# A feed-forward / attention / feed-forward layer: the score bound of the first head pair by chunk, and part of the stage between feed-forward and attention beside the first attention core

### Which function is being tuned?

```python
def reference(x, Q_w, Q_b, K_w, K_b, V_w, V_b, O_w, O_b, U1, V1, b1, U2, V2, b2):
    def attn(x):                       # 16 heads of 64, causal
        q = einsum('bqm,hmd->bqhd', x, Q_w) + Q_b     # k, v alike
        scores = softmax(where(causal, -1e5, einsum('bqhd,bkhd->bhqk', q, k) / 8))
        return einsum('bqhd,hdm->bqm', einsum('bhqk,bkhd->bqhd', scores, v), O_w) + O_b
    def ffn(x):                        # 1024 -> rank 256 -> 4096 -> rank 256 -> 1024
        return gelu(x @ U1 @ V1 + b1) @ U2 @ V2 + b2
    x = x + 0.5 * ffn(layernorm(x))
    x = x + attn(layernorm(x))
    return x + 0.5 * ffn(layernorm(x))
```

### What was edited?

The bridge becomes a generator whose TensorE work is drawn in between the core steps of the first pair. The first pair's score bound is made for each chunk c from the norms of Q in chunk c and of K in chunks 0 to c (`bound0`, `bound0_root`, `bound0_out`), so the core steps of a chunk need only the projections up to that chunk. The Q and K projections of chunks 0 and 1, and the first V projections, go into the third and fourth feed-forward blocks. The diff, cut to its core (left out: buffers that move, and the banks and buffers now handed to the projections and norms as arguments; each of four means has its own buffer):

```diff
     def ln2_tile(c, m, b):
         t = ffn_v2(F1, c, m, b)
         if m % 2:
-            q = ACT if c == NCH - 1 else POOL
-            L.setdefault(("s2", c), []).append(ln_square(q, m // 2, x[:, c], t, L["sqf"], sq))
+            def square():
+                q = ACT if c == NCH - 1 else POOL
+                L.setdefault(("s2", c), []).append(ln_square(q, m // 2, x[:, c], t, L["sqf"], sq))
+            if c == NCH - 1:
+                soon(1500, square)
+            else:
+                square()
     def ln2_stat(c, b):
...
-    def ln2_scale(c, m, q=DVE):
+    def ln2_scale(c, m, q=DVE, slot=1):
         q.need(L["r2", c], L["u1", c])
-        t = q.do(lambda e: e.tensor_tensor(yb[:, c, m, :], x[:, c, m, :], rstd[:, 1, :], OP.mult))
+        t = q.do(lambda e: e.tensor_tensor(yb[:, c, m, :], x[:, c, m, :], rstd[:, slot, :], OP.mult))
         L.setdefault(("y", c), []).append(t)
         if m == NM - 1:
             t_yb[c] = L["y", c]
-            L["rstd1_free"] = L["y", c]
+            if slot == 1:
+                L["rstd1_free"] = L["y", c]
     def f1_break(c, banks):
         lo = 0 if c + 1 < NCH else 1
...
         t_nb[p] = t
         yield 1
-    def v_proj(gr, kt0):
-
-        b = main_bank()
+    def bound0(cs):
+
+        for c in cs:
+            kc = km0[:, c:c + 1]
+            DVE.need(L["m", 0])
+            if c == 0:
+                t = DVE.do(lambda e, kc=kc: e.tensor_copy(kc, nmax[:, 4:5]))
+            else:
+                t = DVE.do(lambda e, c=c, kc=kc: e.tensor_tensor(kc, km0[:, c - 1:c], nmax[:, 4 + c:5 + c], OP.max))
+            DVE.need(t)
+            t = DVE.do(lambda e, c=c, kc=kc: e.scalar_tensor_tensor(
+                uc0[:, c:c + 1], nmax[:, c:c + 1], 1e-12, kc, OP.max, OP.mult))
+        DVE.need(t)
+        v = uc0[:, cs[0]:cs[-1] + 1]
+        L["b0", cs[0]] = DVE.do(lambda e: e.tensor_scalar(v, v, 1e-30, None, OP.max))
+
+    def bound0_root(cs):
+        v = uc0[:, cs[0]:cs[-1] + 1]
+        ACT.need(L["b0", cs[0]])
+        t = ACT.do(lambda e: e.activation(v, v, AF.Ln))
+        ACT.need(t)
+        L["u0", cs[0]] = ACT.do(lambda e: e.activation(v, v, AF.Exp, scale=0.5))
+
+    def bound0_out(cs):
+        b, n = side_bank(), len(cs)
+        v = uc0[:, cs[0]:cs[-1] + 1]
+        PE.need(L["u0", cs[0]], bank_free[b], t_cf)
+        for h in range(2):
+            f = lambda e, h=h: e.matmul(ps[:, b, n * h:n * h + n], sel[:, h, :], v, start=True, stop=True)
+            if h == 0:
+                PE.run(f)
+            else:
+                t = PE.do(f)
+        DVE.need(t)
+        t = DVE.do(lambda e: e.tensor_copy(
+            nb0.rearrange("p (h c) -> p h c", h=2)[:, :, cs[0]:cs[-1] + 1],
+            ps[:, b, 0:2 * n].rearrange("p (h c) -> p h c", h=2)))
+        bank_free[b] = t
+        for c in cs:
+            t_nb0[c] = t
+        yield 1
+
+    t_nb0 = {}
+
+    def v_proj(gr, kt0, b=None):
+
+        b = main_bank() if b is None else b
         PE.need(t_w["v", gr], t_yb[kt0 // 4], bank_free[b])
         for kt in (kt0, kt0 + 1):
             o = 256 * (kt - kt0)
...
             t_z.append(POOL.do(lambda e, h=h, r=r: e.memset(QZ[i][r, h, :], 0.0)))
         POOL.need(POOL.drained())
-    def first_loads():
+    first = [(d_wq, 0, wqk[:, 0]), (d_wk, 0, wqk[:, 1]), (d_wv, 0, wvb[:, :, 0:128]), (d_wv, 1, wvb[:, :, 128:256])]
+    t_first = {}
+
+    def first_load(n):
+        i = n % 3
+        SP.need(st_free[i])
+        t_first[n] = ld_st[i].load(SP, stg[:, i, :], first[n][0][first[n][1]].rearrange("p a f -> p (a f)"))
+
+    def first_cast(n):
+        i = n % 3
+        POOL.need(t_first[n], t_sc)
+        dst = first[n][2]
+        st_free[i] = POOL.do(lambda e: e.tensor_copy(dst, stg[:, i, :].rearrange("p (a f) -> p a f", a=NM)))
+        if n < 2:
+            t_w["qk"[n], 0] = st_free[i]
+        else:
+            t_w.setdefault(("v", 0), []).append(st_free[i])
+
+    def first_stage():
         w_stage_free[0] = w_stage_free[1] = L["sq1f"]
         for w in range(2):
-            wqk_load(0, w)
-        vb_load(0)
+            wqk_load(1, w)
     t_cf = []
-    put(1, 20, v_ones, 0)
-    put(2, 20, q_zeros, 1)
-    put(3, 1, first_loads)
-    put(3, 1, lambda: t_cf.append(ld_cf.load(SP, sel[:, :, :], d_cf)))
-    for w in range(2):
-        put(3, 6 + w, wqk_cast, 0, w)
-    for j in range(2):
-        put(3, 10, wv_load, 0, j)
-        put(3, 17, wv_cast, 0, j)
-    put(3, 23, lambda: [go(v_proj(0, kt)) for kt in (0, 2)])
-    put(3, 24, lambda: [wqk_load(1, w) for w in range(2)])
+    for n in range(3):
+        put(1, 10, first_load, n)
+    put(1, 12, vb_load, 0)
+    put(1, 12, lambda: t_cf.append(ld_cf.load(SP, sel[:, :, :], d_cf)))
+    for n in range(4):
+        put(2, n, first_cast, n)
+        if n == 0:
+            put(2, 0, first_load, 3)
+    put(2, 4, v_ones, 0)
+    put(2, 5, q_zeros, 1)
+    put(2, 22, first_stage)
+
+    put(2, 18, lambda: go(qk_proj(0, 0, 0, b=5)))
+    put(2, 25, lambda: go(qk_proj(0, 1, 0, b=7)))
+    put(2, 27, lambda: go(norm(0, 0, 0, 5)))
+    put(2, 28, lambda: go(norm(0, 1, 0, 6)))
+    put(2, 29, lambda: go(v_proj(0, 0, 7)))
+    put(2, 31, lambda: go(v_proj(0, 2, 5)))
+    put(3, 16, lambda: go(qk_proj(0, 0, 1, b=5)))
+    put(3, 19, lambda: go(qk_proj(0, 1, 1, b=6)))
+    put(3, 21, lambda: go(norm(0, 0, 1, 7)))
+    put(3, 23, lambda: go(v_proj(0, 4, 5)))
+    put(3, 24, lambda: go(norm(0, 1, 1, 6)))
+    put(3, 27, bound0, (0, 1))
+    put(3, 31, bound0_root, (0, 1))
     vslot_free = [t_one, t_one]
     stream(F1, NCH)
-    qk_free[1] = t_z[:2]
     POOL.need(F1["t_u2"][127], F1["t_gelu"][127])
     q_zeros(0)
-
-
-
-    go(qk_proj(0, 0, 0))
-    for m in range(NM):
-        ln2_tile(3, m, (5, 3, 4, 0, 1, 2)[m % 6])
-    mean_out(3, 5)
-    L["rmb", 1] = F1["qm_free"][1]
-    for kt in (4, 6):
-        go(v_proj(0, kt))
-    go(qk_proj(0, 1, 0, ACT))
-    L["sqf"] = t = ln_sum(3, sq, L["s2", 3])
-    ACT.need(t, t_eps, L["rstd1_free"])
-    bank_free[3] = t = ACT.do(lambda e: e.activation(var[:, 1, :], ps[:, 3, :], AF.Ln, bias=epsc))
-    ACT.need(t)
-    L["r2", 3] = ACT.do(lambda e: e.activation(rstd[:, 1, :], var[:, 1, :], AF.Exp, scale=-0.5))
-    go(norm_mid(0, qk_proj(0, 0, 1), [(0, 0)]))
-    for m in range(NM):
-        ln2_scale(3, m, POOL if m % 2 else DVE)
-    go(norm_mid(0, qk_proj(0, 1, 1, ACT), [(1, 0)]))
-    go(norm_mid(0, qk_proj(0, 0, 2), [(0, 1)]))
-    go(norm_mid(0, qk_proj(0, 1, 2, ACT), [(1, 1)]))
-    go(norm_mid(0, v_proj(0, 8), [(0, 2)]))
-    go(v_proj(0, 10))
-    go(norm_mid(0, qk_proj(0, 0, 3), [(1, 2)]))
-    wqk_cast(1, 0)
-    go(qk_proj(0, 1, 3, ACT))
-    wqk_cast(1, 1)
-    v_ones(1)
-    go(norm_mid(0, v_proj(0, 12), [(0, 3)]))
-    go(norm_mid(0, v_proj(0, 14), [(1, 3)]))
-    bound(0)
-    bound_root(0)
-    L["vbuse", 0] = t_V[0, 15]
-    go(bound_out(0))
-    qk_free[0] = t_z[2:]
+    for b in range(3):
+        bank_free[b] = [F1["t_gelu"][g] for g in range(125, 128) if g % 3 == b]
+
+
+
+    def bridge():
+        yield from v_proj(0, 6)
+        for m in range(NM):
+            if m == 1:
+                yield from bound0_out((0, 1))
+            ln2_tile(3, m, main_bank())
+            yield 1
+            yield 1
+        mean_out(3, main_bank())
+        L["v1f", 1] = [F1["qm_free"][1], L["mud", 2], L["mud", 3]]
+        qk_free[0] = [t_z[2:], F1["qm_free"][1]]
+        yield 1
+        yield 1
+        yield from qk_proj(0, 0, 2)
+        yield from qk_proj(0, 1, 2, ACT)
+        if len(L["s2", 3]) < 4:
+            run_due(1e12)
+        b = main_bank()
+        L["sqf"] = t = ln_sum(b, sq, L["s2", 3])
+
+        def root():
+            ACT.need(t, t_eps, F1["rstd0_free"])
+            bank_free[b] = tl = ACT.do(lambda e: e.activation(var[:, 0, :], ps[:, b, :], AF.Ln, bias=epsc))
+            ACT.need(tl)
+            L["r2", 3] = ACT.do(lambda e: e.activation(rstd[:, 0, :], var[:, 0, :], AF.Exp, scale=-0.5))
+            for m in range(NM):
+                ln2_scale(3, m, POOL if m % 2 else DVE, 0)
+
+        for m in range(NM):
+            yield 1
+        root()
+        yield from norm_mid(0, v_proj(0, 8), [(0, 2)])
+        yield from norm_mid(0, v_proj(0, 10), [(1, 2)])
+        bound0((2,))
+        soon(1500, lambda: bound0_root((2,)))
+        yield from qk_proj(0, 0, 3)
+        wqk_cast(1, 0)
+        if ("u0", 2) not in L:
+            run_due(1e12)
+        yield from bound0_out((2,))
+        yield from qk_proj(0, 1, 3, ACT)
+        wqk_cast(1, 1)
+        yield from norm_mid(0, v_proj(0, 12), [(0, 3)])
+        yield from norm_mid(0, v_proj(0, 14), [(1, 3)])
+        bound0((3,))
+        soon(1500, lambda: bound0_root((3,)))
+        L["vbuse", 0] = t_V[0, 15]
+        L["v1f", 1].append(nsqb_free)
+        v_ones(1)
     ORDER = [(0, 0), (1, 0), (0, 1), (1, 1), (2, 0), (2, 1), (3, 0), (3, 1)]
...
         s = (p + 1) % 2
         lo = 256 if r == n - 1 else 0
         sl = i % 2
-        PE.need(t_e.get(i - 2), t_QK[p])
```

(87 more changed lines are left out.)

### What does the profiler show before the change?

One profiled execution on the slowest core, in us unless ns is written; L12 is line 12 of the kernel. 1 busy time (PEld: TensorE's weight loads), 2 busy tenths in 40 slices (PEclk: granted clock), 3 DMA queues, 4 the chain that ended last, 5 costly groups with the idle time before them and its releaser, 6 DMA issues.

```text
span 890.6 us, 13035 instructions; the slowest of 8 cores (887.3 to 890.6 us)
## 1 busy us (share of the span) xinstructions
PE 823.2 (92%) x4114; PEld 398.2 (45%) x4114; DVE 419.0 (47%) x623; ACT 627.3 (70%) x789; POOL 278.2 (31%) x269
## 2 busy tenths in 40 slices
PE   4899899996789999999999999999799999999997
PEld 1334344443445545455454554544344444444442
DVE  2366666445645473653736536375242340233132
ACT  2665656553078898998989989899765626766764
POOL 0544945512122221312213122121131134071910
PEclk9899999998899999999999999999899999999999
DMA  8897004200022000320003100022600010022122
GB/s 252 252 315 277 1 1 66 84 12 0 1 60 72 24 1 1 62 69 25 2 1 79 52 25 1 1 95 95 213 1 1 0 48 1 32 76 84 24 95 95
DMA packets 17929, 57.83 MB, mean 65 GB/s; under 512 B 2116, under 2 KB 3524, under 8 KB 17352
## 3 DMA queue, kind: packets, MB, share of 16 engines
q1 hardware_dynamic: 17864, 57.00, 21.1%
HBM read 43.35 MB, written 13.64 MB: 64 GB/s over the span
## 4 chain that ended last, share of the span: by engine, by line
PE 80%; DVE 7%; issue 5%; ACT 4%; DMA 3%; SPq 0%; DVEq 0%; ACTq 0%
PE ps L919 14%; PE ps L956 12%; PE ps L659 12%; PE ps L265 10%; PE ps L759 6%; PE ps L1104 6%; PE ps L248 5%; PE ps L250 5%; PE ps L189 3%; DMA stg<-v 2%; PE ps L711 2%; PE ps L221 2%; ACT pt L931 1%; PE ps L283 1%; PE ps L285 1%
## 5 line engine op out<-in xcount | busy, mean ns | idle before, releaser
L931 ACT ACTIVATE pt<-ps,small 128x1024 bf16<-128x1024 f32 x320 | 320.2, 1026 | 70.7 <-PE ps L919 66.6
L255 ACT ACTIVATE hb<-ps,cols 128x512 bf16<-128x512 f32 x256 | 173.3, 687 | 91.6 <-PE ps L250 90.6
L940 POOL TENSOR_TENSOR pt<-pt,cb 128x256 bf16<-128x256 bf16 x128 | 85.6, 681 | 339.2 <-ACT pt L931 338.8
L919 PE MATMUL ps<-QZ,KM 128*128 128x512 bf16 (+1 forms) x640 | 179.0, 362 | 5.3 <-ACT pt L931 4.7
L956 PE MATMUL ps<-pt,V 128*128 128x512 bf16 (+3 forms) x640 | 171.9, 351 | 0.0
L659 PE MATMUL ps<-yb,wqk 128*128 128x512 bf16 x512 | 141.2, 384 | 6.5 <-DVE small L715 6.3
L956 PEld LDWEIGHTS ps<-pt,V 128*128 128x128 bf16 x640 | 63.0, 98 | 66.9 <-issue 3.2
L919 PEld LDWEIGHTS ps<-QZ,KM 128*128 128x128 bf16 x640 | 61.3, 99 | 67.5 <-issue 21.1
L265 PE MATMUL ps<-hb,u2b 128*128 128x512 bf16 x256 | 76.2, 383 | 2.5 <-ACT hb L255 1.9
L265 PE MATMUL ps<-hb,u2c 128*128 128x512 bf16 x256 | 75.4, 379 | 1.8 <-ACT hb L255 1.4
L759 PE MATMUL ps<-wvb,yb 128*128 128x256 bf16 x512 | 75.6, 279 | 0.6 <-DVE small L715 0.5
(11 more groups left out here) (122 smaller groups left out, 913.4 us busy)
## 6 DMA issues: line engine op xcount, KB each, us to landing
x<-x SPq DMA_DIRECT2D x16, 512.0 KB, 12.7
out<-x SPq DMA_DIRECT2D x32, 256.0 KB, 2.4
stg<-u SPq DMA_DIRECT2D x10, 512.0 KB, 12.4
stg<-v SPq DMA_DIRECT2D x10, 512.0 KB, 11.8
wst<-wq SPq DMA_DIRECT2D x8, 512.0 KB, 3.6
wst<-wk SPq DMA_DIRECT2D x8, 512.0 KB, 4.4
wst<-wv SPq DMA_DIRECT2D x8, 512.0 KB, 8.8
wos<-wo SPq DMA_DIRECT2D x8, 512.0 KB, 3.9
```

What stands on the lines that cost most here:

```text
L255: F["t_gelu"][g] = ACT.do(lambda e: e.activation(F["hb"][:, g % 4, :], ps[:, b, :], AF.Gelu_apprx_tanh, bias=cols[:, C_B1 + fc:C_B1 + fc + ...
L919: f = lambda e, j=j, kt=kt: e.matmul(ps[:, 2 * sl + j, lo:TC], KM[s][:, 128 * kt:128 * (kt + 1)], QZ[s][:, h, TC * c + lo:TC * (c + 1)], s ...
L931: t_e[i] = ACT.do(lambda e: e.activation(pt[:, i % 4, :, lo:TC], ps[:, 2 * sl:2 * sl + 2, lo:TC], AF.Exp, bias=nbias[:, 2 * (p % 2) + h:2 ...
L940: L["pt", i] = POOL.do(lambda e, v=v: e.tensor_tensor(v, v, mask, OP.mult))
```

### What were the times without the change?

| what | before |
|---|---|
| median of 3 runs (lowest to highest) | 892.41 us (892.12 to 893.26) |
| the profiled execution's own time | 892.09 us |
| its span on the slowest core | 890.6 us |
| TensorE matmuls busy | 823.2 us (92%) |
| ScalarE busy | 627.3 us (70%) |
| VectorE busy | 419.0 us (47%) |
| GpSimd busy | 278.2 us (31%) |
| share of the chain that ended last: TensorE, VectorE | 80%, 7% |

### Faster or slower?

Run time stayed within half a per cent, up by 0.31%.

| what | before | after |
|---|---|---|
| median of 7 runs (lowest to highest) | 892.41 us (891.18 to 893.26) | 895.13 us (894.62 to 895.99) |
| profiled execution: time, span | 892.09, 890.6 us | 894.62, 893.1 us |
| TensorE matmuls busy | 823.2 us | 825.9 us |

The kernel became slightly slower: the ratio of the times is 1.0031, with a 95% interval of 1.002 to 1.0043. The forecast was 880 us.

What follows compares the result with a forecast made beforehand. TensorE was taken as the limit in the first pair's core but not in the bridge: 17.1 us idle plus about 5 us slow clock, some 22 us, less about 10 us of new waits, leaves 12: 880 us, range 873 to 888.

Steps and rivals of the forecast that it cites:

- TensorE's idle time between feed-forward and attention: In the bridge and first 3.20 us of the core, TensorE idles 15.65 + 1.41 = 17.1 us, counted as gain.
- about 5 us of busy time at half clock: Same place: V matmuls slow after waits, 2.5 us excess counted twice for two or three slow stretches, counted as gain.
- The norm chain of chunk 3 now runs behind useful matmuls.: In the merged first pair, chunk 3's norm, tile updates and scaling on VectorE would be covered by TensorE work; no separate size.
- The projections that go into the blocks cost there what they save.: Projections moved into the feed-forward blocks would add there the time they save in the bridge, so net nothing.
- About 10 us of new waits.: Estimated loss taken off the gain of some 22 us, in four terms: tile updates, zeroing, last block's break, chunk 2's bound with masks.
- The tile updates on two banks: Term of the new waits: two or three us at the tile updates, where only two banks alternate.
- the zeroing: Term of the new waits: two us at zeroing the other Q buffer, which the first scores now wait for.
- the fourth block with its break: Term of the new waits: two us in the last feed-forward block's break, where fewer matmuls cover the norm's roots.
- Chunk 2's bound and chunk 3's roots and scaling: Term of the new waits: three or four us for chunk 2's bound and masks queued on GpSimd behind chunk 3's scaling.
- The other side: Strongest way to lose: VectorE limits the merged stage, masks late behind scaling, waits over 22 us, 896 us; slower got 0.08.

### Why was the prediction wrong?

**The main cause.** The change was meant to be paid by TensorE's idle time between feed-forward and attention, some 17 us, and by about 5 us of busy time at half clock there. It removed none of the idle time. On one core, from the third feed-forward block to the start of pair 1, TensorE idles 19.5 us before and 21.3 us after, and the whole stretch lasts 192.4 and 192.1 us; of the 5 us some 2.1 came, as TensorE's busy time fell from 172.9 to 170.8 us. What then made the kernel slower is a small part of the same diff that the prediction put at nothing: it spreads the next head pair's projections over 37 core steps and not 39 (35 and not 37 in pair 6), and pairs 1 to 5 last 55.5 to 55.8 us in place of 55.0, pair 6 57.0 in place of 55.7, on the same core. With the spread alone put back the kernel took 0.9999 of the time before (0.9989 to 1.0009); with the whole change, 1.0031. At the end of each pair no projections are then left to fill the core steps, and TensorE gets fewer matmuls done (20 in place of 24 in the last 4 us of pair 3).

**"The norm chain of chunk 3 now runs behind useful matmuls."** This step failed: the chain's longest wait came along. In the merged stage, from the end of the fourth feed-forward block to pair 1, the eight tiles of chunk 3's scaling stand in one piece on VectorE and GpSimd, and a norm's reduction that a V projection waits for stands behind them, so TensorE waited 5.9 us, then ran some microseconds at half clock (the granted clock is 0.50 from 240 to 244 us). The separate stage of the kernel before (the bridge) had had such a wait too, 6.3 us. With seven of the eight tiles left out the merged stage fell from 99.1 to 92.1 us, and the kernel from 1.0031 to 0.9994 of the time before. It is not a matter of the piece alone: with the tiles given out one by one on VectorE the stage fell to 96.9 us and the wait moved to chunk 3's Q projection (4.4 us); with chunk 2's bound moved ahead of them the 5.9 us came apart into smaller waits and the stage lasted 100.0 us on the slowest core. At that point of the program the core steps of chunks 0 and 1 are used up, those of chunk 2 wait for its bound, and nothing independent is left. That this shortage is the last cause is argued from the order of the program; the run with chunk 2's bound moved ahead, which was to show it, did not free the stage, and the cause behind the tiles stays open.

**"The projections that go into the blocks cost there what they save."** This failed as well, by some 4 us. By the durations of 8 Q or K matmuls (1.73 us) and 32 V matmuls (3.49 us), four Q and K projections, half of those V matmuls and four norms of some 0.2 us are about 9.5 us; the two blocks grew by 10.6 + 2.9 = 13.5 us. The rest is a new collision: the casts of the first weights on GpSimd ran beside VectorE's scaling of chunk 0, tiles took some 1.4 us (9.79 us for seven), the eviction behind them came late, and TensorE waited 3.4 us and then had a stretch at half clock (mean 0.97 over the block). With the casts put some steps later the block fell by 4.7 us. The Trainium skill, page "SBUF — State Buffer", section "Who interferes with whom", says that a VectorE instruction with two SBUF inputs contends with a GpSimd instruction that reads SBUF. The traces agree: the tile takes 0.68 us alone, 1.43 us when GpSimd scales at the same time.

**"About 10 us of new waits."** Three of the four terms were too large, one far too small, and three were missing. The tile updates on two banks cost 1.3 us of waits (two or three forecast), the zeroing 0.7 (two), and the fourth block with its break idles 0.7 us more than before (two). Chunk 2's bound and chunk 3's roots and scaling cost 5.9 + 1.6 + 0.9 us and a half clock (three or four). Not in the sum at all were the third block's 3.4 us, the late bound at the end of the first pair, and the longer pairs. The late bound is a wait of TensorE of 2.8 us for the root of pair 1's bound; the first pair's 210 units of projections exceed the 201 handed out to its steps, but the wait was 2.4 us with 10 more handed out beside three other repairs, and 2.4 us with chunk 2's bound moved ahead alone, so its cause stays open.

**The other side was seen, though with the wrong weight.** The way to lose that I named, VectorE as the limit of the merged stage with work late behind the scaling, at 896 us, is near the measured 895; it got a chance of 0.08. That the number fits is in part luck. VectorE is busy for 54.86 of the merged stage's 99.10 us and full only around the scaling, no mask made TensorE wait for more than 0.2 us, and TensorE idles 16.5 us there, not over 22. The work behind the scaling is late and cancels the gain; the loss beyond that is the spread.

**Gains that didn't arrive.** The later casts saved 4.7 us in their block and 0.16% of the whole, the scaling left out 7.0 us in its stage and 0.37%. Pair 1 lasted 57.2 and 58.0 us in them in place of 55.5, since the clock fell behind the late bound. Four repairs together (the later casts, chunk 2's bound ahead of the scaling, the spread put back, 10 more units for the first pair) reached 0.9985 (0.9974 to 0.9996), not the sum of their stages, as the merged stage lasted 100.5 us on one core and 103.1 on the slowest, more of it at half clock (mean 0.95 and 0.92). How to arrange that stage so that its idle time really goes was not found.

### What carries over to other kernels?

Moving TensorE's work into another stage pays only if the chain on the other engines that made it wait gets independent work beside it at the moment of the wait; list, for the longest wait, what TensorE's own program order has next, since a moved generator can carry its wait along unchanged. Read every line of a diff that touches a steady stage: half a microsecond in each of the pairs outweighed the whole rearrangement. GpSimd work that reads SBUF beside VectorE's two-input tiles doubled their time (0.68 to 1.4 us), so put it beside VectorE work on PSUM: the later casts ran beside the tile updates from PSUM, which took 0.75 us with a cast beside them and without.

### What was not expected of the hardware?

After one and the same wait the clock fell on one core and not on another, in one kernel and one execution. In the kernel after, both cores have a 2.8 us wait for the bound of pair 1 and 1.19 us of busy TensorE in the 4 us around it. Windows, first of core 3:

```profile
300.00:304.00 4.00, 1.19 (x11) 0.81 (x9) 1.76 (x5) 0.41 (x2) 0.46 (x1) 1.00 0.00 0
304.00:308.00 4.00, 4.00 (x23) 2.01 (x24) 0.16 (x1) 2.74 (x3) 1.29 (x2) 1.00 0.00 0
```

then of core 1:

```profile
296.00:300.00 4.00, 1.19 (x10) 0.80 (x9) 1.76 (x5) 0.41 (x2) 0.39 (x1) 1.00 0.00 0
300.00:304.00 4.00, 4.00 (x14) 1.65 (x12) 0.16 (x1) 1.80 (x2) 1.23 (x2) 0.57 0.00 0
```

On core 1 TensorE's mean granted clock is 0.57 in the next 4 us, so most of them ran at 1.2 GHz, and 14 matmuls are done where 23 were; pair 1 takes it 57.2 us against 55.5 on core 3. In the kernel after, the clock falls there on two of the eight cores (1 and 2); with the casts put later it does on all eight, and pair 1 lasts 57.1 to 57.2 us on each. What decides between the two isn't shown. So a saving of a few microseconds ahead of a short wait can be given back behind it, as it was here.
